# Sandwich of attention, FFN, quaternion attention and mixture of experts: opening order and placement of the expert tiles

### Which function is being tuned?

```python
x = x + ln(L0_attn(ln(x)))  # 16 heads of 8, causal, bias by relative distance (256 distances)
x = x + ln(L0_ffn(ln(x)))   # silu gate, hidden 384, int weights dequantised
x = x + ln(L1_attn(ln(x)))  # quaternion linears, q and k normalised, 16 heads, not causal,
                            # scores + 0.1 * mean(sin(J))
x = x + ln(L1_ffn(ln(x)))   # router over 8 experts, top 2

def L1_ffn(x):
    probs = softmax(x @ gate_w.T)
    topk_probs, topk_idx = top_k(probs, 2)
    h = gelu(w1[expert] @ x + b1[expert])      # 128 -> 512, for each of the two experts
    y = w2[expert] @ h + b2[expert]            # 512 -> 128
    return sum(y * topk_probs)
```

### Which lines change?

The opening: the first load is now x of batch 0, then the table of relative distances, with a semaphore of its own, then the weights. The copies of shifted distance rows (`toep`) and the sine of J move from ahead of stage H to a stage I, in three steps among those of H. In the first round the second R step of batch 0, which issues eight small loads of q_rel, comes in slot 2, after slot 1 in which the experts' weights (2 MB each for w1 and w2) are issued, and the quaternion weights' loads come in slot 3.

Stage H of the next batch takes two of its steps earlier, in slots 41 and 42, and the other ten from slot 47.

The experts: all 19 X steps of batch 1 now lie in the sixth round, one every two slots from slot 17, instead of 15 steps, one every three slots from slot 13, with the last four in stage N of the last batch. Of the 19 X steps of batch 2, seven lie in stage N of the last batch (five of them in its steps 2 to 6) and twelve in the first four steps of stage D; before, two lay in N and 17 in the steps 0 to 5 of D. The copy of the transposed tile (`xgT`) comes first in VectorE's step, and for batch 2 it is done by ScalarE. ScalarE loads its gelu table at the start of the last N, and the table for exp ahead of the router's exp.

```diff
@@ -87,7 +87,7 @@
             late = 2 if q >= 1 else 0
             put(r, 0, "Q", q - 1, 5)
             if a < B:
-                put(r, 0, "R", a, 1)
+                put(r, 2, "R", a, 1)
                 put(r, 14, "R", a, 1)
                 put(r, 30, "R", a, 1)
             put(r, 0, "A", a - 1, 6)
@@ -104,7 +104,8 @@
             if a == 0:
                 put(r, 1, "W", 0, 46)
             if a + 1 < B:
-                put(r, 45, "H", a + 1, 12)
+                put(r, 41, "H", a + 1, 2)
+                put(r, 47, "H", a + 1, 10)
                 put(r, 52, "R", a + 1, 1)
             put(r, 52, "S", f, 1)
             put(r, SL - 1, "S", f, 1)
@@ -117,10 +118,11 @@
             if q - 1 == 2:
                 put(r, 10, "N", 2, 5)
                 put(r, 18, "N", 2, 15)
-                put(r, 13, "X", 1, NX - 4, 3)
+                put(r, 17, "X", 1, NX, 2)
                 put(r, 33, "C", 0, 4, 3)
                 put(r, 50, "C", 0, 4)
-        yield from [("H", 0)] * 6 + [("R", 0)] + [("H", 0)] * 6
+        for stage in "HHIHHIHHRHHIHHHH":
+            yield (stage, 0)
         for r in range(B + 2):
             a, q = r, r - 2
             if a < B:
@@ -133,13 +135,11 @@
         yield from [("Q", LAST)] * 5
         for k in range(RANKED):
             yield ("N", LAST)
-            if k in (3, 5, 7, 9):
-                yield ("X", LAST - 2)
-            if k >= RANKED - 2:
+            if 2 <= k <= 6 or k >= RANKED - 2:
                 yield ("X", LAST - 1)
         for k in range(NE):
             yield ("D", LAST)
-            yield from [("X", LAST - 1)] * 3
+            yield from [("X", LAST - 1)] * (3, 3, 3, 3, 0, 0, 0, 0)[k]
             yield from [("C", LAST - 2)] * (2, 2, 2, 2, 0, 0, 0, 0)[k]
             yield from [("C", LAST - 1)] * (0, 0, 0, 0, 0, 4, 2, 2)[k]
         yield ("D", LAST)
@@ -339,7 +339,7 @@
 
         ps = ctx.enter_context(nc.psum_tensor("ps", [P, 8, 512], f32))
 
-        ld_x = sem("ld_x")
+        ld_x, ld_rel = sem("ld_x"), sem("ld_rel")
         ld_attn, ld_ffn, ld_quat, ld_moe = sem("ld_attn"), sem("ld_ffn"), sem("ld_quat"), sem("ld_moe")
         ld_rows = sem("ld_rows")
         ld_bias = sem("ld_bias")
@@ -446,10 +446,10 @@
 
         @block.sync
         def _(sp):
+            sp.dma_start(x_all[:, 0, :, :], X[0].rearrange("(t p) e -> p t e", p=P)).then_inc(ld_x, 16)
+            sp.dma_start(rel_in[:], rel_key.rearrange("(a p) d -> p a d", p=P)).then_inc(ld_rel, 16)
             sp.dma_start(w_qkvo[:, 0, :], Wq).then_inc(ld_attn, 16)
-            sp.dma_start(rel_in[:], rel_key.rearrange("(a p) d -> p a d", p=P)).then_inc(ld_attn, 16)
             sp.dma_start(k_bias[:], bk.rearrange("(p a) -> p a", a=1)).then_inc(ld_attn, 16)
-            sp.dma_start(x_all[:, 0, :, :], X[0].rearrange("(t p) e -> p t e", p=P)).then_inc(ld_x, 16)
             for j, w in enumerate((Wk, Wv, Wo)):
                 sp.dma_start(w_qkvo[:, 1 + j, :], w).then_inc(ld_attn, 16)
             sp.dma_start(q_bias[:], bq.rearrange("(p a) -> p a", a=1)).then_inc(ld_attn, 16)
@@ -508,6 +508,8 @@
             def weights(b):
                 sp.dma_start(w1_in, w1.rearrange("(m p) e d -> p m e d", p=P)).then_inc(ld_experts, 16)
                 sp.dma_start(w2_in[:], w2).then_inc(ld_experts, 16)
+                yield
+                yield
                 for m, w in enumerate(MATS):
                     for c in range(4):
                         rows = slice(c * QD, (c + 1) * QD)
@@ -517,7 +519,7 @@
                             sp.dma_start(w_quat[rows, m, p0:p0 + (n - 1) * by + 1:by, :],
                                          w[w0:w0 + (n - 1) * by + 1:by].rearrange("w d o -> d w o")
                                          ).then_inc(ld_quat, 16)
-                for _ in range(45):
+                for _ in range(43):
                     yield
                 sp.wait_ge(heads_zero, 1)
                 for b in range(LAST):
@@ -791,18 +793,27 @@
                 ins.then_inc(act_chain, 1)
                 act.wait_ge(act_chain, chain[0])
 
+            act.wait_ge(ld_attn, 8 * 16)
             act.wait_ge(rel_ps, 1)
             step(nc.scalar.activation(far_bias[:], ps[:, 0, NREL:NREL + 1], ACT.Identity, bias=k_bias[:]))
             copy(rel_rows[:], ps[:, 0, 0:NREL]).then_inc(rel_copied, 1)
-            act.wait_ge(rel_copied, 1)
-            act.wait_ge(toep_base, 2)
-            for i in range(QB):
-                if i == QB // 2:
-                    act.wait_ge(j_ready, 1)
-                    nc.scalar.activation(j_turn, j_row, ACT.Sin, accum_out=j_sum[:]).then_inc(j_ready, 1)
-                    nc.scalar.preload_act_table_set("exp_and_others")
-                c = S - QB - NREL + 1 + i
-                act.dma_start(toep[i:P:QB, c:c + NREL], rel_rows[i:P:QB, :]).then_inc(toep_dma, 16)
+
+            def distances(b):
+                def shift(places):
+                    for i in places:
+                        c = S - QB - NREL + 1 + i
+                        act.dma_start(toep[i:P:QB, c:c + NREL], rel_rows[i:P:QB, :]).then_inc(toep_dma, 16)
+
+                yield
+                act.wait_ge(rel_copied, 1)
+                act.wait_ge(toep_base, 2)
+                shift(range(QB // 2))
+                act.wait_ge(j_ready, 1)
+                nc.scalar.activation(j_turn, j_row, ACT.Sin, accum_out=j_sum[:]).then_inc(j_ready, 1)
+                nc.scalar.preload_act_table_set("exp_and_others")
+                yield
+                shift(range(QB // 2, QB))
+                yield
 
             def full(stage, b, piece):
                 act.wait_ge(b7_full, fill_no[stage, b, piece] + 1)
@@ -938,6 +949,8 @@
                     yield
 
             def norm(b):
+                if b == LAST:
+                    nc.scalar.preload_act_table_set("gelu_apprx_tanh_and_others")
                 yield
                 full("N", b, 0)
                 copy(attnT2, bank7).then_inc(b7_free, 1)
@@ -956,6 +971,9 @@
 
             def by_expert(b):
                 for j in range(NX):
+                    if j < NT and b == BY_GELU:
+                        act.wait_ge(xT_ps.sem, xT_ps.at(b, j + 1))
+                        copy(xgT[:, (b * NT + j) % 2, :], ps[:, 3, 0:P]).then_inc(xgT_ready.sem, 1)
                     n = j - 2
                     if 0 <= n < NT and b != BY_GELU:
                         act.wait_ge(hv_ready.sem, hv_ready.at(b, n + 1))
@@ -991,7 +1009,7 @@
                              ).then_inc(gatesT_ready.sem, 1)
                     yield
 
-            take({"H": head, "W": weights, "A": attention, "F": ffn, "Q": quat, "N": norm, "X": by_expert,
+            take({"I": distances, "H": head, "W": weights, "A": attention, "F": ffn, "Q": quat, "N": norm, "X": by_expert,
                   "D": all_experts})
 
         @block.vector
@@ -1012,27 +1030,31 @@
                 return nc.vector.tensor_copy(o, i)
 
             nc.vector.memset(ps[:, AM, :], 0.0).then_inc(rep_ready, 1)
-            dve.wait_ge(ld_attn, 9 * 16)
+            dve.wait_ge(consts_early, 1)
+            dve.wait_ge(ld_rel, 16)
             copy(rel_first, rel_in[:, 0:1, :].broadcast_to([P, H, D])).then_inc(rep_ready, 1)
             for o in range(OCT):
                 copy(rel_rep[:, :, o, :, :], rel_in[:].unsqueeze(3).broadcast_to([P, NREL // P, D, QB])
                      ).then_inc(rep_ready, 1)
-            dve.wait_ge(rel_copied, 1)
...
+
+            def distances(b):
+                dve.wait_ge(rel_copied, 1)
+                copy(toep[:, 0:NREL], rel_rows[:, 0:1].broadcast_to([P, NREL])).then_inc(toep_base, 1)
+                copy(toep[:, NREL:S], rel_rows[:, NREL - 1:NREL].broadcast_to([P, S - NREL])).then_inc(toep_base, 1)
+
...
+                nc.vector.tensor_scalar(j_row, j_row, PI_IN, -PI_IN, ALU.min, ALU.max).then_inc(j_ready, 1)
+                yield
 
             def carry_wait():
                 return copy(spare[:, 0:1], ident[:, 0:1])
@@ -1352,6 +1374,9 @@
                                             in1=b1_two[GR:GR + MF].bitcast(f32), op=ALU.subtract
                                             ).then_inc(b1_ready, 1)
                 for j in range(NX):
+                    if j < NT and b != BY_GELU:
+                        dve.wait_ge(xT_ps.sem, xT_ps.at(b, j + 1))
+                        copy(xgT[:, (b * NT + j) % 2, :], ps[:, 3, 0:P]).then_inc(xgT_ready.sem, 1)
                     n = j - 2
                     if 0 <= n < NT and b != BY_GELU:
                         dve.wait_ge(tanh_ready.sem, tanh_ready.at(b, n + 1))
@@ -1361,9 +1386,6 @@
                         nc.vector.scalar_tensor_tensor(out=hb[:, n % 3, :], in0=hv[:, m % 2, :], scalar=1.0,
                                                        in1=ps[:, 1 + m % 2, :], op0=ALU.add, op1=ALU.mult
                                                        ).then_inc(hx_ready.sem, 1)
-                    if j < NT:
-                        dve.wait_ge(xT_ps.sem, xT_ps.at(b, j + 1))
```

(23 more changed lines are left out.)

### Where does the old version spend its time?

One profiled execution on the slowest core, in us unless ns is written; L12 is line 12 of the kernel. 1 busy time (PEld: TensorE's weight loads), 2 busy tenths in 40 slices (PEclk: granted clock), 3 DMA queues, 4 the chain that ended last, 5 costly groups with the idle time before them and its releaser, 6 DMA issues.

```text
span 896.0 us, 21018 instructions
## 1 busy us (share of the span) xinstructions
PE 740.5 (83%) x8160; PEld 526.1 (59%) x8160; DVE 424.2 (47%) x1404; ACT 495.6 (55%) x1013; POOL 180.2 (20%) x307
## 2 busy tenths in 40 slices
PE   2779997989878999898989986787886797599994
PEld 1568775767645657565565752465643564468773
DVE  4236526565253545235363745455847636612425
ACT  2346564576557586866658765568554556132331
POOL 4200120000100000010100022223232482225321
PEclk9999998999889999998999998989987999689997
DMA  3420310001500000410001311001411110011011
GB/s 96 146 77 5 144 9 6 5 2 20 165 5 14 16 2 15 144 29 16 9 9 49 95 40 55 20 22 50 134 54 33 56 54 25 18 31 47 20 33 35
DMA packets 72358, 40.43 MB, mean 45 GB/s; under 512 B 42726, under 2 KB 62140, under 8 KB 72132
## 3 DMA queue, kind: packets, MB, share of 16 engines
q1 hardware_dynamic: 70468, 35.81, 14.6%
q0 software_dynamic: 1536, 3.15, 1.2%
q10 hardware_dynamic: 256, 0.13, 0.1%
HBM read 20.98 MB, written 17.96 MB: 43 GB/s over the span
## 4 chain that ended last, share of the span: by engine, by line
PE 56%; DVE 16%; issue 11%; ACT 9%; DMA 4%; SPq 3%; POOL 1%; POOLq 0%; ACTq 0%; DVEq 0%
PE ps L1719 6%; PE ps L1734 5%; PE ps L1589 5%; PE ps L1567 4%; PE ps L1602 4%; PE ps L1794 4%; PE ps L1806 4%; ACT late L936 3%; PE ps L1570 3%; PE ps L1669 2%; PE ps L1817 2%; PE ps L1564 2%; SPq L504 2%; ACT probsT L785 2%; DVE stats L1043 2%
## 5 line engine op out<-in xcount | busy, mean ns | idle before, releaser
L936 ACT ACTIVATE late<-ps,j_bias 128x512 f32<-128x512 f32 x256 | 174.8, 695 | 137.5 <-PE ps L1719 136.6
L1191 DVE TENSOR_REDUCE neg_max<-ps 128x2 f32<-128x32 f32 (+31 forms) x128 | 90.6, 708 | 192.9 <-PE ps L1574 187.2
L1719 PE MATMUL ps<-q_heads,k_parts 128*128 128x512 f32 x256 | 134.5, 539 | 22.4 <-ACT late L936 18.8
L785 ACT ACTIVATE probsT<-ps 128x128 f32<-128x128 f32 (+3 forms) x256 | 98.4, 438 | 63.9 <-PE ps L1589 51.2
L862 ACT ACTIVATE probs<-ps,neg_max 128x16 f32<-128x16 f32 (+31 forms) x256 | 110.5, 495 | 13.4 <-DVE neg_max L1191 13.1
L1589 PE MATMUL ps<-ident,probs 128*128 128x128 f32 x640 | 97.4, 284 | 4.7 <-ACT probs L862 4.7
L655 POOL TENSOR_TENSOR q_wide<-qT,eighth_mask 128x1024 f32<-128x1024 f32 x16 | 31.3, 1956 | 320.7 <-PE ps L1574 182.5
L1719 PEld LDWEIGHTS ps<-q_heads,k_parts 128*128 128x128 f32 x256 | 49.3, 198 | 75.2 <-ACT late L936 53.9
L1589 PEld LDWEIGHTS ps<-ident,probs 128*128 128x128 f32 x640 | 77.0, 145 | 23.4 <-issue 10.4
L1567 PE MATMUL ps<-kT_two,q_wide 64*64 64x262 f32 (+16 forms) x1024 | 74.1, 355 | 4.2 <-ACT probsT L785 2.7
L1734 PE MATMUL ps<-late,v_two 128*9 128x512 f32 x512 | 71.4, 631 | 7.2 <-DVE late L1177 6.1
(11 more groups left out here) (266 smaller groups left out, 1197.5 us busy)
## 6 DMA issues: line engine op xcount, KB each, us to landing
k_parts<-k_half SPq DMA_DIRECT2D x16, 256.0 KB, 3.2
q_parts<-q_half SPq DMA_DIRECT2D x16, 256.0 KB, 3.8
k_parts<-k_parts SPq DMA_DIRECT2D x16, 256.0 KB, 2.9
q_heads<-q_parts SPq DMA_DIRECT2D x64, 64.0 KB, 2.1
x_by_expert<-q_heads SPq DMA_DIRECT2D x3, 960.0 KB, 7.7
probsT<-x_by_expert SPq DMA_DIRECT2D x45, 64.0 KB, 1.9
y_by_expert<-probsT SPq DMA_DIRECT2D x45, 64.0 KB, 1.5
q_rel<-q_by_token SPq DMA_DIRECT2D x128, 8.0 KB, 2.4
```

What stands on the lines that cost most here:

```text
L785: return nc.scalar.activation(o, i, ACT.Copy)
L936: nc.scalar.activation(head_probs[:, i % SLOTS, :], ps[:, banks[i % len(banks)], :], ACT.Exp, bias=j_bias[:]).then_inc(e2_ready.sem, 1)
L1191: nc.vector.tensor_reduce(neg_max[:, n % 4, :], ps[:, k:k + OCT, 0:QS * (n + 1)], axis=AXX, op=ALU.max, negate=True).then_inc(max_ready.se ...
L1719: mm(ps[:, banks[i % R], :], k_parts[:, hg, kc * P:(kc + 1) * P], q_heads[:, hg % 2, g, :], start=True, stop=True).then_inc(s2_ready.sem, 1)
```

### How fast was the old version?

| what | value |
|---|---|
| median of 3 runs | 901.25 us (900.72 to 901.65) |
| profiled execution: its own time | 898.22 us |
| its span in the profile | 896.0 us |
| mean granted TensorE clock | 0.943 |
| TensorE / ScalarE / VectorE / GpSimd busy | 740.5 / 495.6 / 424.2 / 180.2 us |
| chain that ended last | TensorE 56%, VectorE 16%, issue 11%, ScalarE 9%, DMA 4% |
| TensorE busy, 16 to 36 us | 13.93 of 20 us |
| TensorE busy, 36 to 51 us | 7.67 of 15 us |
| TensorE busy, 51 to 110 us | 57.84 of 59 us |
| TensorE busy, 720 to 740 us (sixth round) | 18.64 of 20 us, clock 0.96 |
| TensorE busy, 760 to 775 us (stage N of the last batch) | 7.14 of 15 us |
| TensorE busy, 775 to 785 us (the same stage) | 4.84 of 10 us, clock 0.50 |
| TensorE busy, 865 to 880 us (end of stage D) | 15.00 of 15 us |

### What happened to the run time?

Change in run time: -2.5%.

The changed kernel takes 878.51 us (median of 4 runs, 874.73 to 881.18) against 900.99 us before it (median of 4, 899.11 to 901.65): a ratio of 0.9751 with a 95% interval of 0.971 to 0.9792, some 22 us faster. The execution that was profiled is the longest of the four, 881.18 us with a span of 879.0 us, against a span of 896.0 us before. So the two traces explain 17.0 us, and some 5 us of the difference of the medians lie in the scatter between runs.

A forecast was written before the change was run, and what follows sets the result against it. Two stretches bind: the opening's load chain up to the experts' weights, and stage D at the end, bound by TensorE. Gains of 12 + 9 = 21 us, taken a little short for waits, give 881 us, range 873 to 890 us.

The forecast's parts named there:

- opening worth 11 to 12 us: Kernel opening: x loaded first and toep rows moved end the head about 6 us earlier; eight q_rel issues behind weights, 5.5 us.
- expert tiles worth 9: Stages D, N and sixth round: 15 us gained in D and at its end, less 3 us and 3 us of costs.
- what is gained there should stay: Opening: TensorE is busy 57.84 of the 59 us after the weights land, so the gain of 11 to 12 us stays.
- Stage D is 11 us shorter: Stage D, bound by TensorE: five tile steps leave it for stage N, about 11 us less in D.
- the prices given with it: Stage D: an expert tile costs about 1.15 us for ups, as much for downs, and 0.5 us for transpose and bias.
- Four us more at the end: End of D: VectorE adds the last downs late, busy with batch 2's sums; those come earlier, 4 us more gained.
- Stage N is 3 us longer for five tiles: Stage N: five tiles enter half-idle TensorE stretches, partly at clock 0.50, and the VectorE chain waits at some: costs 3 us.
- The sixth round is 3 us longer: Sixth round, TensorE already busy 18.64 of 20 us: one up and three downs more, closer together, cost 3 us.
- The way to the other side that was named: Stage N, sixth round and opening: lockstep tiles, packing loss and late q_rel give about 904 us; chance of slower 0.04.
- Its third item: Opening, in the slower case: its gain is taken up by a late second q_rel behind the 4 MB of weights.
- The 904 us named there: Whole kernel: end time of about 904 us if the strongest slower case comes; chance of slower 0.04.
- the first two items: Slower case: stage N tiles in lockstep at half clock, some 4 us a step for five; sixth round loses 6 us more.

### Why was the prediction right, and where its terms were wrong?

The forecast was 881 us, 20 us less, from an opening worth 11 to 12 us and expert tiles worth 9. Measured were 878.51 us, 22 us less. **The main cause is that idle time of TensorE was filled at two places. TensorE starts on the experts' weights 13.3 us earlier, and with the next batches' heads also begun earlier 9.3 us of that are left at the start of the fifth round. And five steps of batch 2's tiles leave stage D, which TensorE bounds, for a stage N where it was half idle, which makes D 10.4 us shorter.** The new opening alone takes 894.44 us (ratio 0.9936, 5.8 us less), the moved tiles alone 886.91 us (0.9872, 11.5 us less), and with the five steps put back into D the changed kernel takes 886.87 us. That the total is so near is in part luck: the opening alone brought half of its term, the earlier heads, which had none, brought some 3 us, and stage N came out with the other sign.

1. *The opening brings 11 to 12 us, with the head 6 us earlier and the weights 5.5 us more.* The mechanism is right up to the weights: the first score product came 7.3 us earlier and the first product on the experts' weights 13.3 us, with their transfer at 14 us as before. What failed is the step that what is gained there should stay. With the opening alone the lead (how much earlier the same instruction starts than in the kernel before) went from 13.1 us to 9.2, then to 7.6 and to 6.0 us. The first 4 us are a wait in the DMA queue. The second eight loads of shifted queries (q_rel) stood behind 4 MB in the queue of SyncE and took 13.3 us to issue, where the first eight took 5.2; then came 36 small loads of the quaternion weights in 18.9 us, and only then the third group of q_rel, at 56.14 us; TensorE waited for it until 63.06. With half of the quaternion weights behind the third group the kernel took 871.31 us, the wait was gone and 4.7 us of lead were back. The other losses, 1.6 us behind the wait and about 1.3 us near 122 us, go with stretches of TensorE at the lower clock. The prediction had looked at the second q_rel behind the weights, and only as a rival, but not at the third. The Trainium skill says in "DMA: Bandwidth & Descriptors", section "Queues, rings and completion order", that SyncE owns one row of rings, that each DMA engine takes the descriptors of a ring in order, and that a later load may still complete before an earlier one. The trace agrees with both: the first q_rel load behind the two of 2 MB landed 12.4 us after its issue, where those ahead of them took 2.4 us, and at 36.18 us, 1.2 us before the second of the large ones had landed.
2. *The heads' earlier start* had no term in the sum. It is worth 3.3 us of lead in the traces (1.6 us around TensorE's wait for batch 1's norm, 1.35 us of a stretch at the lower clock, the rest later) and 3.2 us by medians; with it undone the kernel took 881.74 us. It explains most of why the two parts alone make 17 us and the whole 22. The rest is not settled and within the intervals.
3. *Stage D is 11 us shorter.* It was 10.4 us (95.1 to 84.7 us), the same in every kernel that had the five steps outside D, and 94.3 us in the one that had them back. This term was right, though the prices given with it don't make 11: five tiles at 1.15 + 1.15 + 0.5 us would be 14 us. The traces show that D lost five groups of up products but four of down products, as a tile's downs come two steps after its ups: 12.9 us at the same prices.
4. *Four us more at the end, as batch 2's sums come earlier.* It was 1.4 us. This step failed: the tiles were ready earlier, but VectorE's program order was not changed, and the last piece of the sums, 5 us of norm, still stood between the last two expert sums and started only when the seventh was through, at 865.19 us. With the sums one step earlier in that order the end was 9.3 us instead of 11.8, and the kernel took 875.15 us. Ready data don't advance a step whose place in the order is fixed.
5. *Stage N is 3 us longer for five tiles.* The sign was wrong: it was 4.3 us shorter. With the tiles taken out again N was only 2.2 us shorter still, so the price of the tiles was nearly right (3 forecast). What the sum left out is that batch 1's last steps left the chain at the same time: 6.5 us (30.7 to 24.2 us). In the kernel before, their products on TensorE and VectorE's work on them stand in N's chain of waits with 5.7 us. The tiles' presence also changed the clock: in stage N TensorE was at the lower level, 1.2 GHz, for 18.3 us before and 13.0 us with batch 1's steps gone and no tiles of batch 2 put in, but for 6.8 us in all five kernels with the tiles. The two table loads more that ScalarE has there took 1.28 us each and lay in its idle time. The Trainium skill gives about 1.28 us for a load and some 1.38 us of draining besides in "ScalarE: Activation LUTs", section "What ACT_TABLE_LOAD costs". The trace agrees on the load; it shows no second part, as the load at 757.62 us starts 0.02 us after the activation ahead of it, and behind the one that ends at 778.31 us the next activation starts at 778.32.
6. *The sixth round is 3 us longer.* It was 6.0 us in the profiled execution; over the six kernels that had all of batch 1 there it was 2.0 to 6.0 us, 3.7 us in the mean (105.9 us against 102.2). The size was nearly right, and the profiled pair shows the largest of them. In these six the round's length goes with its time at the lower clock: 104.2 us with 10.2 us of it, 104.7 and 104.8 with 13.7, 106.8 twice with 17.1, and 108.2 with 20.5. With 20.5 us of it and the tiles in their old places the round took 102.4 us, so at an equal clock the packing costs more, 5.8 us.
7. *The fifth round* lost 2.5 us that nobody forecast. It is no fixed consequence of the change: of the kernels with the new opening four took 130.75 to 131.03 us there, each with 23.9 us at the lower clock, and two took 128.65 and 129.13 us, with 20.5 us, like 128.58 us before (17.1 us). Why the clock differs isn't shown.

The way to the other side that was named, tiles in lockstep with N's chain at half clock, some 4 us a step, didn't come: the five steps cost 2.2 us together. Nor did the sixth round lose 6 us more than forecast. Its third item, the second q_rel late behind the 4 MB, came in another form: the third q_rel was the late one, and it cost 4.0 us at once and 1.6 us with the lower clock behind it. The 904 us named there are what the first two items give (881 + 17 + 6); with the opening's 12 us lost as well the sum would be 916 us.

### What carries over to other kernels?

Moving a large load forward in a queue moves back everything behind it: follow each later load in that queue to the instruction that waits for it, not just the next one, and put small loads that are needed soon ahead of small ones that are not. Count both sides when a stage is refilled: what leaves its chain may be worth more than what enters costs. And where engines follow one fixed order, a term such as "this now comes earlier" holds only if the step's place in the order moves too.

### What did the runs show of the hardware?

Stretches at TensorE's lower clock shift together with the program and come or go by small changes ahead of them. The lower clock at 144.8 and 185.7 us before is found at 135.5 and 176.5 us after, each 9.3 us earlier like the work itself (its lead is 9.2 us there). The wait for the weights, 2.5 us up to 37.42 us, went with 6.8 us at 1.2 GHz from 36.5 us in the changed kernel. With equal program text up to stage N, the lead at the middle of batch 2's first attention was 9.4, 9.2 and 8.05 us in three kernels (the changed one, the one with the sums earlier and the one with the tiles back in D); differences of 1 to 2 us between single traces mean little here. The profile's records of the clock begin at 56.0 us before and at 33.1 us after, both with the full clock. What the clock was ahead of the first record is seen in equal products. The transposes of the probabilities, two at a time, in the timeline of the kernel before:

```profile
54.31 0.63 PE L1589 MATMUL ps<-ident,probs 128*128 128x128 f32 x2
...
56.62 0.38 PE L1589 MATMUL ps<-ident,probs 128*128 128x128 f32 x2
```

and in that of the changed kernel:

```profile
32.15 0.63 PE L1613 MATMUL ps<-ident,probs 128*128 128x128 f32 x2
...
33.85 0.44 PE L1613 MATMUL ps<-ident,probs 128*128 128x128 f32 x2
...
40.99 0.63 PE L1613 MATMUL ps<-ident,probs 128*128 128x128 f32 x2
...
43.57 0.38 PE L1613 MATMUL ps<-ident,probs 128*128 128x128 f32 x2
```

Two of them take 0.63 us at the lower clock and 0.38 us (0.44 in one place) at the full one. So the kernel before runs at 1.2 GHz up to about 56 us, and the changed one up to about 33 us and then again from 36.5 to 43.3 us, though the column shows 1.00 where there is no record. With the early start of the work the full clock came earlier as well: in the six kernels with the new opening it stands from 41 to 44 us on for 20 us or more, in the two with the old one only from 53.5 and 56.0 us. How much of the 13.3 us that is worth isn't separated.

The queue of SyncE held its issuer: eight loads of 8 KB took 5.2 us to issue with no large load ahead of them and 13.3 us behind two loads of 2 MB, with one single issue of 5.96 us among them.
